# Second cross attention: the turn of the values moved ahead of the turn of the probabilities, and VectorE's closing work moved to the end of its unit

## What was changed

On TensorE, `turn_values(t)` moves from behind `turn(t-2)` and `weigh` to directly behind `score(t)`. On ScalarE, `copy_vo(t)` moves from behind the exponential to the head of the step. On VectorE, `invert` and `norm` of unit t-1 now follow the shift directly, and the residual, statistics, aggregation and epsilon stand behind them. No instruction is added or removed.

```diff
@@ TensorE
                     if t < UNITS:
                         score(t)
+                    if t < UNITS:
+                        turn_values(t)
                     if 0 <= t - 2 < UNITS:
                         turn(t - 2)
                     if t % NU == 1 and 0 <= t // NU - 1 < B:
                         weigh(t // NU - 1, 0)
                     if t % NU == 2 and 0 <= t // NU - 1 < B:
                         weigh(t // NU - 1, 1)
-                    if t < UNITS:
-                        turn_values(t)
@@ ScalarE
                 for t in range(UNITS + 5):
+                    if t < UNITS:
+                        copy_vo(t)
                     if 0 <= t - 2 < UNITS:
                         copy_pT(t - 2)
                     if t < UNITS:
                         exponential(t)
                     if t % NU == 0 and 0 <= t // NU - 3:
                         copy_xT(t // NU - 3)
-                    if t < UNITS:
-                        copy_vo(t)
                     if t < UNITS - PAIRS:
                         act.wait_ge(uv_ready, PAIRS + t + 1)
                         copy_uv(t % PAIRS, t // PAIRS + 1, UV_BANK)
@@ VectorE
                     if t < UNITS:
                         shift(t)
+                    if 0 <= t - 1 < UNITS:
+                        invert(t - 1)
+                        norm(t - 1)
                     if r == 0 and 0 <= b < B:
                         add_y(b)
-                    if 0 <= t - 1 < UNITS:
-                        invert(t - 1)
-                    if r == 0 and 0 <= b < B:
                         statistics(b)
                     if r == 1 and 0 <= b < B:
                         aggregate(b)
-                    if 0 <= t - 1 < UNITS:
-                        norm(t - 1)
-                    if r == 1 and 0 <= b < B:
                         add_eps(b)
```

## The computation

```python
q = x @ Wq; k = context @ Wk; v = context @ Wv          # 16 heads x 64
sim = jnp.einsum('bhid,bhjd->bhij', q, k) * SCALE
attn = jax.nn.softmax(sim, axis=-1)
out = jnp.einsum('bhij,bhjd->bhid', attn, v)
return out.transpose(0, 2, 1, 3).reshape(B, Nq, INNER_DIM) @ Wo + bo
# then x = _layernorm(x + ...)
```

## Where the time went without the edit

| what | number |
|---|---|
| time, median of 3 | 1263.65 us (1263.62 to 1264.09) |
| the profiled execution | 1262.89 us, span 1260.8 us |
| stage, first and last score matmul | 659.4 and 1007.8 us |
| window 700 to 820 us: busy PE, DVE, ACT | 118.61, 87.12, 83.27 of 120 us; granted clock 1.00 |
| PE's weight loads of the turned probabilities (L1691) waiting for DVE's L1829, 590 to 1000 us | 19.4 us, 32 times, longest 1.0 us |
| DVE waiting for the scores (L1809 for L1682), whole stage | 92.9 us, 96 times |
| mean of one: DVE residual (L1834), statistics (L1838), reciprocal (L1824), normalisation (L1829) | 281, 294, 168, 475 ns |
| mean of one: ACT copy of `contexts` (L1750), exponential (L1755) | 684, 460 ns |

### Profiler output for the unedited kernel

The page is one execution under the profiler, slowest core; times in us unless marked ns, Lnnn a source line. Parts: engine busy times, 40 slices in busy tenths (PEclk is TensorE's granted clock), DMA queues, the critical chain, the costliest instruction groups (busy, mean ns, idle before and its releaser), DMA issues. The chain is left out here.

```text
span 1260.8 us, 27910 instructions
## 1 busy us (share of the span) xinstructions
PE 1104.0 (88%) x10294; PEld 874.8 (69%) x10295; DVE 951.3 (75%) x2361; ACT 859.4 (68%) x1636; POOL 468.4 (37%) x579
## 2 busy tenths in 40 slices
PE   6739999987887899999879999999999927888886
PEld 3427777777346577777668898888988725666664
DVE  5946777758768699999837777777777827999996
ACT  5626888854357588888727666676677616888885
POOL 3966667721002133333310011110111134777774
PEclk9868999987999799999979999999999968999999
DMA  4000000020000200000010000000000012122110
GB/s 113 1 8 2 2 2 2 2 54 1 1 1 2 59 2 2 2 2 2 2 32 1 1 1 1 1 1 1 2 2 1 1 62 80 60 72 73 66 50 18
DMA packets 32472, 24.80 MB, mean 20 GB/s; under 512 B 9930, under 2 KB 32022, under 8 KB 32342
## 3 DMA queue, kind: packets, MB, share of 16 engines
q1 hardware_dynamic: 31766, 23.03, 6.1%
q10 hardware_dynamic: 576, 0.00, 0.0%
HBM read 8.34 MB, written 2.10 MB: 8 GB/s over the span
## 5 line engine op out<-in xcount | busy, mean ns | idle before, releaser
L1607 POOL TENSOR_TENSOR xattn_rstd<-xattn_ve,pow_half 128x1 f32<-128x1 f32 x32 | 17.6, 551 | 329.7 <-DVE xattn_ve L1846 329.7
L1809 DVE TENSOR_REDUCE xattn_negmax<-psum 128x4 f32<-128x308 f32 x128 | 61.3, 479 | 92.9 <-PE psum L1682 92.9
L1750 ACT ACTIVATE xattn_uv<-psum 128x616 f32<-128x616 f32 x124 | 84.8, 684 | 41.4 <-PE psum L1659 41.4
L1755 ACT ACTIVATE xattn_sc<-xattn_sc 128x308 f32<-128x308 f32 x128 | 58.9, 460 | 64.2 <-DVE xattn_sc L1816 60.6
L918 POOL TENSOR_TENSOR xattn_sc<-xattn_sc,xattn_negmax 128x616 f32<-128x616 f32 x64 | 77.8, 1216 | 52.1 <-DVE xattn_negmax L1187 52.1
L1192 DVE TENSOR_REDUCE ffn_negmax<-psum 128x8 f32<-128x1024 f32 x64 | 78.0, 1220 | 25.2 <-PE psum L1000 23.5
L1659 PE MATMUL psum<-ctxT,xattn_at 96*128 96x154 f32 x512 | 89.6, 297 | 1.5 <-DVE xattn_bt L1862 1.4
L1133 ACT ACTIVATE attn_pT<-psum 128x1024 f32<-128x1024 f32 x64 | 65.3, 1020 | 34.2 <-PE psum L1018 34.2
L1682 PE MATMUL psum<-xattn_uv,xT 128*128 128x308 f32 x256 | 87.6, 423 | 0.9 <-DVE xattn_uv L1865 0.9
L1192 DVE TENSOR_REDUCE attn_negmax<-psum 128x8 f32<-128x1024 f32 x64 | 77.8, 1215 | 13.9 <-PE psum L1000 13.9
L1659 PE MATMUL psum<-ctxT,xattn_bt 96*128 96x154 f32 x512 | 87.9, 294 | 0.0
(11 more groups left out here) (321 smaller groups left out, 3222.6 us busy)
## 6 DMA issues: line engine op xcount, KB each, us to landing
ffn_selected<-experts SPq DMA_DIRECT2D x64, 192.0 KB, 2.1
x<-in_x_dram SPq DMA_DIRECT2D x8, 256.0 KB, 4.7
out_dram<-x SPq DMA_DIRECT2D x8, 256.0 KB, 2.3
front_cin<-in_ctx_dram SPq DMA_DIRECT2D x4, 231.0 KB
w_gate<-in_L_ffn_w_gate_dram SPq DMA_DIRECT2D x1, 512.0 KB, 4.3
w_up<-in_L_ffn_w_fc_dram SPq DMA_DIRECT2D x1, 512.0 KB, 6.9
w_down<-in_L_ffn_w_proj_dram SPq DMA_DIRECT2D x2, 256.0 KB, 6.1
xattn_wq<-in_L_xattn_Wq_dram SPq DMA_DIRECT2D x1, 512.0 KB, 4.1
```

What stands on the lines that cost most here:

```text
L1607: nc.gpsimd.tensor_tensor(rstd[:, b % 2:b % 2 + 1], ve[:, b % 2:b % 2 + 1], core.pow_half[:, 0:1], ALU.pow).then_inc(rstd_done, 1)
L1750: nc.scalar.activation(uv[:, n % 2, :, :, 2 * nk * j:2 * nk * (j + 1)], core.psum[:, bank:bank + 2, 0:WIDE].rearrange("p u (b k) -> p u b ...
L1755: nc.scalar.activation(probabilities(u), probabilities(u), ACT.Exp, scale=scale).then_inc(p_ready, 1)
L1809: nc.vector.tensor_reduce(negmax[:, u % 2, :], scores(u), X_AXIS, ALU.max, negate=True).then_inc(max_step, 1)
```

## Forecast, written ahead of the run

The prediction took TensorE to bound the stage; winning 0.25 to 0.28 us in each of the 30 elements with `contexts`, about 8 us, with nothing changed behind the stage, gave 1255.5 us, range 1252.5 to 1259.5.

## Timing with the edit

The kernel takes 1251.75 us (median of 4 runs, 1250.62 to 1254.31) beside 1263.87 us before. The profiled execution takes 1251.74 us, its span is 1249.6 us, 11.2 us less than before. The interval covers a gain of 9.9 to 14.9 us, so the traces' 11.2 and the medians' 12.1 us are the same result.

A forecast was written before the change was run, and what follows sets the result against it.

The forecast's parts named there:

- Which engine binds: In this stage TensorE bounds, busy for 118.61 of 120 us, so only a stop of its list can be won.
- Normalisation as the first limit, copy as the second: Probabilities' transposes wait for VectorE's normalisation until 769.46; `contexts` needs ScalarE's copy, ending at 769.95, so normalisation alone wins little.
- The size of the stop: At the probabilities' transposes, 0.81 us after the score's start against 0.53 us unhindered: TensorE loses about 0.28 us per element.
- The copy's start: On ScalarE, copy_vo moved ahead lets the composed tile's copy start at 769.00 instead of 769.27, and `contexts` at about 769.79.
- A few tenths at the end of the stage: The last eight units, without `contexts`, run by latency; the earlier normalisation may give a few tenths there.
- The strongest way to slower: VectorE's residual and statistics delay the next maximum about 0.25 us; reaching TensorE in 32 elements without gain, 1271.5 us; slower: chance 0.04.
- TensorE's own move: On TensorE, the values' transposes, placed ahead of the probabilities' wait for the normalisation, fill 0.2 to 0.3 us of it.

## Afterwards

### Why the prediction was right in its direction and too small in its size

**The main cause.** Once per batch element TensorE stood still before the probabilities' transposes, and the change takes this stop away whole: from one score's start to the next that step took 2.50 us and takes 2.12 us. The 0.38 us, in each of some 29 elements, are the 11 us by which the stage is shorter. Two waits, for VectorE's normalisation and for ScalarE's copy of the composed tile, stood at nearly the same moment, so the order of neither engine alone could take the stop away. With VectorE's order alone the kernel took 1264.95 us, with ScalarE's alone 1263.66 us, beside 1263.67 us before. With both, but TensorE's order as before, it took 1260.29 us.

**Which engine binds: right.** TensorE's list bounded the stage, and only its stops could be won. The busy share did not show how much: 118.61 of 120 us busy is 99%, yet 3.4% of the element's time (0.38 of 11.19 us) was won. The Trainium skill (page "Perfetto Trace Analysis", section "Identifying the Most-Contended Engine") says that the busy share of matmuls is a poor measure of the way to the roofline, as pipelined matmuls look smaller in a trace, and names the share of peak arithmetic and the busy share of weight loads in its place. The trace agrees: from 700 to 820 us the time of the weight loads rose from 106.96 to 111.42 us, by 4%, as did the number of matmuls, from 869 to 901, while the matmuls' own busy time rose by 1%.

**Normalisation as the first limit, copy as the second: right.** The prediction said that with the normalisation alone moved little would be won, since `contexts` would then wait for ScalarE's copy of the unit before. With VectorE's order alone that wait appeared, 9.2 us in 30 waits, and nothing was won. The normalisation itself comes 0.33 us earlier, where 0.4 us were forecast: it started 0.30 us after the score's start and starts 0.03 us before it.

**The size of the stop: this step failed.** The prediction took the stop from the score's start to the first transpose, 0.81 us against 0.53 us where nothing is awaited, and so 0.28 us. It let nearly all of that go, but no more. The stop cost 0.38 us. Behind the 0.28 us the three transposes took 0.38 us until the next group began, where a running TensorE takes 0.33 us. `contexts` in turn started just behind the copy and ran 0.04 us longer than in the kernel after. With ScalarE's order alone, where the copy comes early and the normalisation late, the step took 2.46 us, which shows the two parts: 0.34 us for the normalisation's wait and 0.04 us for the copy. The right measure lay in the trace before, from the score that precedes the wait to the next score. The unit ahead of it has as many transposes and no wait, and its score stands in the timeline of the kernel before:

```profile
766.54 0.68 PE L1682 MATMUL psum<-xattn_uv,xT 128*128 128x308 f32 x2
```

From there to the score at 768.65 it took 2.11 us, and from 768.65 to 771.15 2.50 us. The 0.39 us between them, for 30 elements, give 11.7 us and a time of 1251.95 us, 0.2 us from the measured one. With the stop mis-sized, the range, which began at 1252.5 us, lay too high by the little that it missed.

**The copy's start: right in effect, off in size.** The prediction let the copy start when the exponential ends, 0.35 us after the score's start. It starts 0.25 us after it: in the kernel after, the copy begins 0.37 us after the exponential's start, though that one is shown with 0.46 us. The copy is through at 765.74, and the weights of `contexts` are loaded 0.05 us later. With VectorE's order alone, where they waited for the copy, they also came 0.05 us behind it (770.19 and 770.14). So the copy did not cap the gain, but hardly any room is left there.

**A few tenths at the end of the stage: the number came, its reason is not borne out.** From the closing reciprocal root of the twenty-ninth batch element to that of the last, the kernel takes 20.45 us and took 20.68 us, 0.23 us less. But with TensorE's and ScalarE's orders changed and VectorE's as before, these are 20.24 us, so the earlier normalisation is not what shortens the end.

**The strongest way to slower: it is real, and TensorE's move hides it.** The residual and statistics now delay the next unit's maximum. It starts 0.89 us after the score's start (765.72 to 764.83) instead of 0.72 us, so 0.17 us later, where 0.25 us were forecast. The delay passes on to the next normalisation, which ends only at 767.55. In the kernel after nothing of it is lost: the next step takes 3.23 us, and took 3.24 us. But with VectorE's and ScalarE's orders changed and TensorE's as before, it reached TensorE's list: the probabilities' transposes waited for this normalisation, and the step took 3.38 us.

**TensorE's own move: right in its reason, but that was not all.** It was credited with filling 0.2 to 0.3 us of the wait, and the values' two transposes take 0.21 us ahead of the probabilities' (765.35 to 765.56). With TensorE's and ScalarE's orders changed and VectorE's as before, the kernel took 1255.93 us and the element 10.93 us, two thirds of the gain. What the prediction did not see is that the same transposes also cover the later normalisation one step further on. With VectorE's and ScalarE's orders changed and TensorE's as before, the element took 11.00 us and the kernel 1260.29 us. That is half of the gain in an element, and less in the whole, as the end of the stage grew by 1.4 us. No run here has TensorE's order alone, or TensorE's and VectorE's without ScalarE's, so what these give is not shown.

### What to carry to other kernels

Price a stop of an engine between two points at which it surely runs, such as one score and the next, not up to the first instruction that starts again. Before moving one awaited thing, look for what the next instructions wait for: here either of two waits removed alone gave at most 0.04 us per element, both together 0.19 us, and both with TensorE's move 0.38 us. When work is moved behind an awaited step, ask what it delays next: here it was the following unit's normalisation, which cost 0.15 us per element until TensorE had other work ahead of it. When a copy is moved to the head of an in-order list, move its producer forward too: with ScalarE's order alone the end of the stage took 3.1 us more.

### What was not expected of the hardware

A stop of TensorE can cost more than the delay of the first instruction behind it. With VectorE's order alone, the four matmuls of `contexts` behind the wait for the copy are shown with 0.79 us, where they take 0.69 us in a running list. In a running list the weight load starts ahead of its matmul, 765.46 beside 765.56 us for the probabilities after the change; behind that wait both start together, at 770.19 us. That the load is no longer hidden is the likely reason, which no run here isolates. The Trainium skill (page "TensorE: Matmul & The Clock Gate", section "Architectural detail: the array is 16× 32×32, not 1× 128×128") says that TensorE's queue can pull weight loads ahead of matmuls still in flight; the trace agrees where the list runs, with those 0.10 us.
